# Layer 1's causal linear attention: one stage over four batches, with a mask inside a query tile and a running sum of key-value products between tiles

## What was changed

The loop over batches is replaced by one stage that holds all four batches. The projections run first for all batches, with two sets of three PSUM banks; ScalarE scales the queries and keys out of PSUM and squares them, VectorE sums the squares. One reciprocal root is then computed for all batches at once. Exp runs for all batches, then Ln for all, and GpSimd adds 1e-6. In the last part scores are computed for the diagonal tiles only and masked in one operation; for the other key tiles the products of keys and values (64x65) are summed up over the tiles on VectorE, and each query tile is multiplied with the sum of the tiles before it, added in PSUM to the product of its masked scores and the values. Queries are copied by VectorE and keys by ScalarE, and the buffers for turned queries and keys, scores and sums are doubled.

```diff
                         passes.turn(pe, j, xa if j == 0 else ya)
                         passes.by_token(pe, j, weight)
 
-        def layer1_attention(b, x_all, attended):
+        def layer1_attention(x_all, attended):
 
             with Stage("l1a") as sg:
-                tensor_done, vector_done, scalar_done, vchain = (
-                    sg.sem(n) for n in ("tensor_step", "vector_step", "scalar_step", "vector_chain"))
-                qk = sg.sb("qk", [Q, T, 2, D])
-                v1 = sg.sb("v1", [Q, T, D + 1])
-                qT = sg.sb("qT", [D, S])
-                kT = sg.sb("kT", [D, S])
-                sT = sg.sb("sT", [Q, T, S])
+                turned, x_copied, projected, v_copied, qk_copied, squared, summed, scaled, powers, softened, shifted = (
+                    sg.sem(n) for n in ("x_turned", "x_copied", "projected", "v_copied", "qk_copied", "squared", "summed",
+                                        "scaled", "powers", "softened", "shifted"))
+                qk_turned, q_copied, k_copied, scored, masked, kv_ready, prefix_ready, nd_ready, finished, vchain = (
+                    sg.sem(n) for n in ("qk_turned", "q_copied", "k_copied", "scored", "masked", "kv_ready",
+                                        "prefix_ready", "nd_ready", "finished", "vector_chain"))
+                xTs = sg.sb("xTs", [D + 1, B, S])
+                qk = sg.sb("qk", [Q, B, T, 2, D])
+                sq = sg.sb("sq", [Q, 2, T, 2, D])
+                v1 = sg.sb("v1", [Q, B, T, D + 1])
+                qT = sg.sb("qT", [D, 2, S])
+                kT = sg.sb("kT", [D, 2, S])
+                sT = sg.sb("sT", [Q, 2, T, Q])
+                prefix = sg.sb("prefix", [D, 2, T - 1, D + 1])
+                sums = sg.sb("sums", [Q, 3, B, 2 * T])
+                num = sg.sb("num", [Q, T, D])
                 den = sg.sb("den", [Q, T])
+                flat = lambda b: qk[:, b].rearrange("p t c d -> p (t c) d")
+                project_banks = lambda b: ps[0:Q, 2 + 3 * (b % 2):5 + 3 * (b % 2), 0:384].rearrange("p b (a n) -> p b a n", a=2)
                 block = sg.block()
-                place = [(0, 0), (2, 0), (3, 0), (4, 0), (5, 0), (5, 192)]
-                flat = qk[:, :, :, :].rearrange("p t c d -> p (t c) d")
 
                 @block.sync
                 def _(sp):
                     clear_previous(sp, sg.sems)
 
+                @block.tensor
+                def _(pe):
+                    def project(b):
+                        pe.wait_ge(x_copied, b + 1)
+                        if b >= 2:
+                            pe.wait_ge(v_copied, b - 1)
+                            pe.wait_ge(qk_copied, b - 1)
+                        for t in range(T):
+                            mm = pe.matmul(project_banks(b)[:, t // 2, t % 2, :], xTs[:, b, Q * t:Q * t + Q], w["l1a_qkv"][:, :],
+                                           start=True, stop=True)
+                        mm.then_inc(projected, 1)
+                    def turn_qk(b):
+                        pe.wait_ge(shifted, b + 1)
+                        if b >= 1:
+                            pe.wait_ge(q_copied, b)
+                            pe.wait_ge(k_copied, b)
+                        for c in range(2):
+                            mm = turn(pe, 2 * c, qk[:, b, :, c, :])
+                        mm.then_inc(qk_turned, 1)
+                    def scores(b):
+                        pe.wait_ge(q_copied, b + 1)
+                        pe.wait_ge(k_copied, b + 1)
+                        if b >= 1:
+                            pe.wait_ge(masked, b)
+                            pe.wait_ge(prefix_ready, b)
+                        for t in range(T):
+                            tile = slice(Q * t, Q * t + Q)
+                            mm = pe.matmul(ps[0:Q, 4 + t // 3, Q * (t % 3):Q * (t % 3) + Q], kT[:, b % 2, tile], qT[:, b % 2, tile],
+                                           start=True, stop=True)
+                        mm.then_inc(scored, 1)
+                        for t in range(T - 1):
+                            mm = pe.matmul(ps[0:D, 6, (D + 1) * t:(D + 1) * t + D + 1], qk[:, b, t, 1, :], v1[:, b, t, :],
+                                           start=True, stop=True)
+                        mm.then_inc(kv_ready, 1)
+                    def outputs(b):
+                        pe.wait_ge(masked, b + 1)
+                        pe.wait_ge(prefix_ready, b + 1)
+                        if b >= 1:
+                            pe.wait_ge(finished, b)
+                        for t in range(T):
+                            dst = ps[0:Q, 7, (D + 1) * t:(D + 1) * t + D + 1]
+                            mm = pe.matmul(dst, sT[:, b % 2, t, :], v1[:, b, t, :], start=True, stop=(t == 0))
+                            if t:
+                                mm = pe.matmul(dst, qT[:, b % 2, Q * t:Q * t + Q], prefix[:, b % 2, t - 1, :], start=False, stop=True)
+                        mm.then_inc(nd_ready, 1)
+                    for b in range(B):
+                        if b >= 1:
+                            pe.wait_ge(x_copied, b)
+                        turn(pe, 0, x_all[:, b]).then_inc(turned, 1)
+                        if b >= 1:
+                            project(b - 1)
+                    project(B - 1)
+                    turn_qk(0)
+                    for b in range(B):
+                        scores(b)
+                        if b + 1 < B:
+                            turn_qk(b + 1)
+                        outputs(b)
+                @block.scalar
+                def _(act):
+                    for b in range(B):
+                        act.wait_ge(projected, b + 1)
+                        act.activation(qk[:, b].rearrange("p (b a) c d -> p b a (c d)", a=2), project_banks(b)[:, :, :, 0:128],
+                                       ACT.Copy, scale=0.125).then_inc(qk_copied, 1)
+                        act.wait_ge(qk_copied, b + 1)
+                        if b >= 2:
+                            act.wait_ge(summed, b - 1)
+                        act.activation(sq[:, b % 2], qk[:, b], ACT.Square).then_inc(squared, 1)
+                    for b in range(B):
+                        act.wait_ge(scaled, b + 1)
+                        act.activation(flat(b), flat(b), ACT.Exp).then_inc(powers, 1)
+                    for b in range(B):
+                        act.wait_ge(powers, b + 1)
+                        act.activation(flat(b), flat(b), ACT.Ln, bias=1.0).then_inc(softened, 1)
+                    for b in range(B):
+                        act.wait_ge(qk_turned, b + 1)
+                        if b >= 2:
+                            act.wait_ge(scored, b - 1)
+                        act.copy(halves(kT[:, b % 2, :]), two(2, D)).then_inc(k_copied, 1)
+                @block.gpsimd
+                def _(pool):
+                    for b in range(B):
+                        pool.wait_ge(softened, b + 1)
+                        pool.tensor_scalar(flat(b), flat(b), 1e-6, None, ALU.add).then_inc(shifted, 1)
                 @block.vector
                 def _(dve):
                     link = Chain(dve, vchain)
-                    dve.tensor_copy(x[:, :, :], x_all[:, bass.ds(b, 1)].rearrange("p a t d -> p (a t) d"))\
-                       .then_inc(vector_done, 1)
-                    link(dve.memset(v1[:, :, D:D + 1], 1.0))
-                    dve.wait_ge(tensor_done, 1)
-                    dve.tensor_copy(halves(xT[0:D, :]), two(0, D)).then_inc(vector_done, 1)
-                    dve.wait_ge(tensor_done, 2)
-                    qkv = ps[0:Q, 2:5, 0:384].rearrange("p b (a n) -> p b a n", a=2)
-                    pairs = lambda t: t.rearrange("p (b a) n -> p b a n", a=2)
-                    link(dve.tensor_scalar(pairs(qk[:, :, :, :].rearrange("p t c d -> p t (c d)")), qkv[:, :, :, 0:128],
-                                           0.125, None, ALU.mult))
-                    link(dve.tensor_copy(pairs(v1[:, :, 0:D]), qkv[:, :, :, 128:192]))
-                    sum2, inv, tmp = (st[:, j, 0:12] for j in range(3))
-                    s2 = sT[:, 0:3, 0:512].rearrange("p a (b d) -> p a b d", d=D)
-                    sqr = sT[:, 0, 0:384].rearrange("p (g d) -> p g d", d=D)
-                    for half in range(2):
-                        part = flat[:, 6 * half:6 * half + 6, :]
-                        link(dve.tensor_tensor(sqr, part, part, ALU.mult))
-                        link(dve.tensor_reduce(sum2[:, 6 * half:6 * half + 6], sqr, AX.X, ALU.add))
+                    def sum_squares(b):
+                        dve.wait_ge(squared, b + 1)
+                        dve.tensor_reduce(sums[:, 0, b, :], sq[:, b % 2].rearrange("p t c d -> p (t c) d"), AX.X, ALU.add)\
+                           .then_inc(summed, 1)
+                    dve.memset(xTs[D:D + 1, :, :], 1.0)
+                    link(dve.memset(v1[:, :, :, D], 1.0))
+                    for b in range(B):
```

(111 more changed lines are left out.)

## The program it belongs to

```python
def _L1_attn_ref(x, qkv_w, qkv_b, proj_w, proj_b, ...):
    qkv = x_f32 @ qkv_w + qkv_b
    q, k, v = jnp.split(qkv, 3, axis=-1)
    q = q / scale                      # scale = 8
    k = k / scale
    q = q / jnp.maximum(jnp.linalg.norm(q, axis=-1, keepdims=True), 1e-12)
    k = k / jnp.maximum(jnp.linalg.norm(k, axis=-1, keepdims=True), 1e-12)
    q = jax.nn.softplus(q) + 1e-06
    k = jax.nn.softplus(k) + 1e-06
    kv = jnp.einsum('btd,bte->btde', k, v)
    kv_sum = jnp.cumsum(kv, axis=1)
    k_sum = jnp.cumsum(k, axis=1)
    num = jnp.einsum('btd,btde->bte', q, kv_sum)
    den = jnp.maximum(jnp.einsum('btd,btd->bt', q, k_sum)[..., None], 1e-06)
    num = jnp.clip(num, -10000.0, 10000.0)
    attn_out = num / den
    ...
```

## Where the time went without the edit

| | us |
|---|---|
| time, median of 3 runs | 2982.39 (2978.28 to 2987.96) |
| the profiled execution's own time | 2978.85 |
| its span in the trace | 2977.0 |
| TensorE matmul (PE) busy | 2121.1 (71%) |
| TensorE weight load (PEld) busy, beside PE | 1426.3 (48%) |
| VectorE (DVE) busy | 1743.6 (59%) |
| ScalarE (ACT) busy | 761.1 (26%) |
| GpSimd (POOL) busy | 112.6 (4%) |

### One profiled run, no edit

How to read it: one execution, slowest core, us unless ns; L and a number is a source line. 1 busy time by engine, 2 the same in 40 slices (tenths; PEclk the granted TensorE clock), 3 DMA queues, 4 the chain that set the end, 5 groups by cost and what they waited for, 6 DMA issues and landing times. The chain is left out here.

```text
span 2977.0 us, 38118 instructions
## 1 busy us (share of the span) xinstructions
PE 2121.1 (71%) x14652; PEld 1426.3 (48%) x14652; DVE 1743.6 (59%) x3530; ACT 761.1 (26%) x1560; POOL 112.6 (4%) x332
## 2 busy tenths in 40 slices
PE   5666671974888888544462996994878888867948
PEld 5665651753454444343342563882333333446636
DVE  2333346636656656454346544555998999967556
ACT  1121112210444545101010332232421413113213
POOL 2000000000010000000000320000000000000000
PEclk9855575885678868555555555995555555558968
DMA  2001001000000000000000000003000000000000
GB/s 79 35 1 36 35 13 45 1 1 1 1 1 1 1 1 1 0 0 0 0 1 0 1 1 1 1 1 75 12 6 0 12 1 1 0 1 1 1 1 9
DMA packets 15476, 28.34 MB, mean 10 GB/s; under 512 B 7755, under 2 KB 13634, under 8 KB 14548
## 3 DMA queue, kind: packets, MB, share of 16 engines
q1 hardware_dynamic: 14787, 25.87, 3.4%
q0 software_dynamic: 512, 0.03, 0.0%
HBM read 22.95 MB, written 2.95 MB: 9 GB/s over the span
## 5 line engine op out<-in xcount | busy, mean ns | idle before, releaser
L1946 DVE TENSOR_REDUCE l2a_score<-ps 128x96 f32<-128x1536 f32 (+2 forms) x252 | 391.8, 1597 | 59.8 <-PE ps L1858 34.7
L1855 PE MATMUL ps<-l2a_moving,l2a_steady 60*128 60x512 bf16 x684 | 243.4, 613 | 57.5 <-ACT l2a_moving L2045 26.9
L631 ACT ACTIVATE l0f_probs_t<-ps 96x384 f32<-96x384 f32 x336 | 159.9, 489 | 168.2 <-PE ps L559 113.0
L716 DVE TENSOR_REDUCE l0f_neg_max<-ps 96x1 f32<-96x288 f32 (+4 forms) x240 | 129.2, 552 | 113.0 <-PE ps L539 105.0
L539 PE MATMUL ps<-l0f_kT,l0f_qT 96*96 96x288 bf16 (+4 forms) x448 | 138.6, 351 | 4.6 <-DVE l0f_neg_half L716 4.6
L559 PE MATMUL ps<-l0f_qT,l0f_kT 99*96 99x384 bf16 x336 | 132.9, 405 | 11.6 <-DVE l0f_qT L623 9.7
L1899 PEld LDWEIGHTS ps<-l2a_v,l2a_weightT 128*128 128x128 f32 (+3 forms) x400 | 93.4, 321 | 39.8 <-issue 32.5
L1899 PE MATMUL ps<-l2a_v,l2a_weightT 128*128 128x64 f32 (+3 forms) x400 | 109.7, 433 | 0.0
L536 PE MATMUL ps<-mask,ident 96*96 96x96 bf16 (+2 forms) x304 | 82.9, 273 | 34.9 <-DVE l0f_neg_max L716 18.3
L1876 PE MATMUL ps<-pack_w,l2a_weight 128*128 128x128 f32 x200 | 62.3, 436 | 55.4 <-DVE l2a_weight L1963 47.6
L2010 ACT ACTIVATE l2a_powers<-l2a_best,l2a_neg_max 128x8 f32<-128x8 f32 x72 | 21.6, 300 | 311.4 <-DVE l2a_neg_max L1968 311.4
(11 more groups left out here) (671 smaller groups left out, 4773.9 us busy)
## 6 DMA issues: line engine op xcount, KB each, us to landing
fno_mixw<-in_fw_mix SPq DMA_DIRECT2D x4, 2304.0 KB, 7.8
txt_weights<-in_pack_up SPq DMA_DIRECT2D x2, 1294.0 KB, 12.1
l_parts<-l2p_split SPq DMA_DIRECT2D x8, 216.0 KB, 5.0
l_loose_q<-l_parts SPq DMA_DIRECT2D x24, 72.0 KB, 2.6
l_loose<-l_parts SPq DMA_DIRECT2D x8, 216.0 KB
l_loose<-in_c_sum_moving SPq DMA_DIRECT2D x1, 936.0 KB
l_loose<-in_c_sum_moving SPq DMA_DIRECT2D x1, 864.0 KB
pack_w<-in_pack_w SPq DMA_DIRECT2D x1, 752.0 KB, 4.8
```

The lines of the kernel that those rows point to most:

```text
L631: act.activation(probs_t[:, j % (2 * G), :, :], ps[0:Q, 4 + j % 2, 0:E * Q].rearrange("p (e n) -> p e n", e=E), ACT.Exp).then_inc(probs_re ...
L716: dve.tensor_reduce(out, src, AX.X, ALU.max, negate=True).then_inc(reduced, 1)
L1855: mm = pe.matmul(dst, steady[rows_p, b % 2, 128 * t:128 * t + 128], moving[rows_p, b % 2, 512 * u:512 * u + 512], start=True, stop=(u < t))
L1946: dve.tensor_reduce(score[:, i % 3, R * u0:R * u1], src, AX.X, ALU.max).then_inc(reduced, 1)
```

## Expected

Attention was taken as bound by serial per-batch chains across engines, 167.7 us. New terms sum to 80 us, 88 us less: 2894 us; a partly higher clock, about 10 us, gives 2884 us, range 2866 to 2906.

## Timing with the edit

Faster: a run takes 3.2% less time than it did.

| | before | after |
|---|---|---|
| time, us (median) | 2985.18 (2978.28 to 2995.15, 4 runs) | 2890.85 (2882.64 to 2901.32, 4 runs) |
| the profiled execution's own time, us | 2978.85 | 2901.32 |
| span of the trace, us | 2977.0 | 2899.5 |
| granted clock of TensorE, whole span | 0.652 | 0.655 |
| the attention stage in the trace, us | 167.7 | 84.8 |

The ratio of the times is 0.9683, 95% interval 0.9635 to 0.9732: between 80 and 109 us less. The time lies in the stated range, 7 us above the forecast of 2884 us.

What follows compares the result with a forecast made beforehand.

Steps and rivals of the forecast that it cites:

- dropped products: Attention: score products past the diagonal tile with their copies and 10 of 21 output products were to be removed.
- pipelining over batches: Attention: four serial passes of about 41.9 us a batch become one stage; what is not removed is pipelined over batches.
- four terms: Attention stage: projections 24 us, unhidden middle about 17 us, products 35 us, tail and stage end 3 us; together 80 us.
- The projections: Start of the stage: about 5.2 us a batch, 21 us, plus 3 us for entry, memset and first copy: 24 us.
- the middle: Between projections and products: last copy, Square, sums, root, Exps, table load, Ln, GpSimd's add, turns, copies; unhidden, about 17 us.
- the tail: End of the attention stage: tail and stage end together were put at 3 us.
- The root chain: Reciprocal root in the attention: 10 operations per chain, three of four chains removed.
- The products: Last part of the stage: 56 passes, 9.3 us a batch, more than VectorE's some 4 us; 35 us in all.
- The step that failed: Two dense TensorE runs in the stage may partly get clock 1.00 instead of 0.50, worth about 10 us: 2884 us.
- clock bonus: The about 10 us for a partly higher TensorE clock in the stage, taking 2894 us to 2884 us.
- The rival that did not come: Attention: waits keep batches serial, GpSimd's add takes some 10 us a batch; nothing gained, 2995 us; within 0.3% 0.02, slower 0.02.

## Review

### Why the prediction was close, and where it missed

**The main cause.** The whole kernel went from 2985.18 to 2890.85 us, ratio 0.9683 (0.9635 to 0.9732), and layer 1's attention from 167.7 to 84.8 us in the traces. Those 82.9 us are 2.8% of the time, inside the interval. They come from two parts, each worth nearly the same with and without the other. Letting the batches share one stage is the larger: with the new arithmetic but one stage per batch the attention took 134.3 us, so the sharing is worth 49.5 us. The cheaper arithmetic is the other: with one shared stage but all scores and 21 output products a batch it took 119.5 us, so the running sum and the diagonal-only mask are worth 34.7 us. That run also keeps the next batch's turns waiting for the copies of the scores, which use the same PSUM banks, so the 34.7 us are not TensorE's passes alone.

**Where the shared stage wins.** The forecast put the gain down to dropped products and to pipelining over batches, and took the stretch between projection and products (sums of squares, root, Exp, table load, Ln, add, turn, copies), in which TensorE waits, as paid once, about 17 us. It took 17.8 us, against 14.4 us for a single batch in the run with one stage per batch, where it is paid four times: 57 us. That is 40 of the 49.5 us. Overlap in the product part gave little beyond the turns: a batch alone took 10.5 us from its first scores to its last output, and a batch in the shared stage 10.48 us with the next batch's turns (2.1 us) included.

**Where the arithmetic wins.** In the kernel before, a batch took 17.8 us from its first scores to the end of its outputs:

```profile
1368.04 7.14 PE L975 MATMUL ps<-l1a_qT,l1a_kT 64*96 64x512 f32 x14 [0.84 <-DVE l1a_kT L931]
...
1385.87 0.55 DVE L944 TENSOR_SCALAR y<-ps 96x384 f32<-96x384 f32 x1 [7.14 <-PE ps L981]
```

With the new arithmetic and one stage per batch it took 10.5 us, so some 29 of the 33.4 us between 167.7 and 134.3 lie there. The other 4 us lie in the rest, where work was moved between engines and the loop was taken out; no run separates these two.

**What the forecast had right.** Its sum had four terms. The projections were put at 24 us and took 22.4; the middle 17, and took 17.8; the tail 3, and took 2.7. The middle held GpSimd's add, for which it had no row, at a price it did not state. TensorE does set the pace of the products: busy for 40.43 of 41.90 us. The root chain, counted as ten operations, has twelve in the trace, 2.4 us for one batch before and 2.8 us for all four after.

**The term that was mis-sized.** The products were put at 35 us, from 56 passes a batch at 0.166 us, and took 41.9. The price came from 42 passes whose weights all had 96 rows, that is, lay on 96 partitions. In the new outputs the weights alternate between 96 rows (masked scores) and 64 rows (turned queries), and each change costs 0.19 us. Nine changes a batch make 1.7 us, 6.8 us in four batches. Reordering the products so that five changes remain, at the same number of passes, shortened the stage from 84.8 to 81.8 us, as 16 changes at 0.19 us should. That these 6.8 us match nearly the whole miss is partly chance, as smaller differences nearly cancel. Passes at one height in the outputs cost 0.16 us, not 0.166. The ten key-value passes, with weights of 64 columns, took 1.27 us where 1.66 was counted, 1.6 us less in four batches. And in the last batch, with no turns left to do, TensorE waited 1.41 us for the running sum, a wait that the forecast put at nothing.

The Trainium skill says in "TensorEngine Tiling (Array Packing)", section "Key Properties", that changing the tiling mode, not just the tile, drains TensorE. The extra time at each change of row height in the trace would fit that; that the two heights run in different modes is not shown by a row.

**The step that failed.** The forecast took a further 10 us off because a dense run of TensorE might be granted the higher clock, as a later stage was. It was not: the granted clock was 0.50 in every part of the stage, 40.43 busy of 41.90 us in the products included. So the stage gained 82.9 us where the forecast, with its clock bonus, had 98. The row it leaned on was also misread: it was called dense float32 work, but in that stretch of 30 us at 1.00 (1876 to 1906 us of the trace before) TensorE ran 113 bf16 products of 128 rows and 384 columns among 144 float32 passes of 85 rows and 64 columns.

**What stays open.** The total came out only 7 us from the forecast although the stage ended 15 us above it; that closeness is luck. By the stage's gain alone the kernel would have come to about 2902 us, still in the range. The whole kernel gained 94 us by the medians, 11 us more than the stage, and in the runs with one stage per batch and with all scores the medians gained 39 and 55 us where the stage gained 33.4 and 48.2. The stage's gain lies inside the interval of the whole for the change itself (80 to 109 us) and for one stage per batch (24 to 48), and just below it for all scores (49 to 67). Unchanged code varies by as much: up to the attention five profiled executions took between 1334.6 and 1360.5 us, and the later stage l1f took 175.8 us at a clock of 0.54 in one and 182.5 us at 0.50 in the others. Right behind the attention, 48 float32 passes of 65 rows took 7.83 us at 0.50 before and after, but 4.92 and 4.89 us, at 0.84 on average with 1.00 for part of the time, in the runs with one stage per batch and with all scores. Why the same passes were granted either level is not shown, and with one trace of each kernel it is not settled whether the extra gain is more than this scatter.

**The rival that did not come.** The danger named was that many cross-engine waits keep the batches serial and GpSimd's add takes some 10 us a batch, a figure from no row. In the product part TensorE was idle for 1.5 of 41.9 us. The add took 2.12 us for a 96x768 tile and only the first stands on the chain.

### What to carry to other kernels

When a small stage runs once per batch, look for the stretch in which the costly engine waits for a chain of short operations: sharing the stage makes it paid once, and here that was worth more (49.5 us) than the cheaper arithmetic (33 to 35 us). Take a pass's price from rows of the same kind, and ask whether successive weights have the same height; where two heights alternate, group the products by height as far as the sums allow. Do not count on a higher clock from a dense stretch: look first whether the row that shows it holds the same kind of work, and remember that here even identical passes ran at 0.50 in one execution and at 1.00 in another.

### What the runs showed of the hardware that was not expected

- A change between weights of 96 and of 64 rows cost 0.19 us at a granted clock of 0.50, more than a whole pass of these outputs (0.16 us, weights of 96 columns and 65 columns streamed).
- TensorE was busy for 40.43 of 41.90 us with float32 products of 64 and 96 rows and stayed at 0.50. A later stage of the kernel before, in which bf16 products of 128 rows and float32 passes of 85 rows took turns, was busy for 30.00 of 30.00 us at 1.00.
- The same 48 float32 passes of 65 rows, in the stage right behind the attention, took 7.83 us at 0.50 in the kernels before and after, and 4.92 us when the new attention ran as one stage per batch, where the granted clock was 0.84 on average, 1.00 at first and then 0.50.
- Adding a constant to a 96x768 float32 tile took 2124 ns on GpSimd; the same operation had taken 556 ns on VectorE in the kernel before, 3.8 times less. The Trainium skill puts GpSimd at 2 times slower than VectorE for streaming elementwise work ("Trainium Architecture — The Big Picture", section "The five engines, in one table"); the measured factor decides here.
